# Second attention with heads: query and output matrices folded once, raw context as keys and values

### What is the reference?

```python
    def _L1_xattn_ref(value, key, query, Wv, Wk, Wq, Wo, bo):
        ...
        v = value.reshape(N, Lv, HEADS, HEAD_DIM)
        k = key.reshape(N, Lk, HEADS, HEAD_DIM)
        q = query.reshape(N, Lq, HEADS, HEAD_DIM)
        v = jnp.einsum('nlhd,ed->nlhe', v, Wv)
        k = jnp.einsum('nlhd,ed->nlhe', k, Wk)
        q = jnp.einsum('nlhd,ed->nlhe', q, Wq)
        energy = jnp.einsum('nqhd,nkhd->nhqk', q, k)
        attention = jax.nn.softmax(energy * EMBED ** (-0.5), axis=3)
        out = jnp.einsum('nhqk,nkhd->nqhd', attention, v).reshape(N, Lq, EMBED)
        return out @ Wo.T + bo
    ...
    x = x + jnp.tanh(g_xattn[1]) * _L1_xattn_ref(ctx_1024, ctx_1024, _layernorm(x, axis=-1), L1_xattn_Wv, L1_xattn_Wk, L1_xattn_Wq, L1_xattn_Wo, L1_xattn_bo)
```

### What was edited?

- `fold`, in `phase_experts(0)` between the last shared block and `norm_T(2)`: POOL spreads the three matrices to block-diagonal ones once (three products, behind the last scatter). PE turns the three; ACT copies them; PE multiplies query with key matrix (128x128) and value matrix with both halves of `Wo` (two of 128x256); ACT copies both results (`folded_query`, `folded_out`); PE goes on to `norm_T(2)` when both are there.
- In layer 1 there is no K product: POOL masks `ctxT` itself. Of the first two batches, group 0 is masked by POOL and group 1 by ACT, at the start of its program. There is no V product: SP loads each batch's context rows from memory into `ts`, and ACT copies them to the place of the values.
- Q is one product with `folded_query`, WO uses `folded_out`. `sel_r` and `sel` are kept from layer 0. POOL clears the values' room behind its first masks.
- K0, K1 and V no longer take part in the round of ACT's four PSUM banks.

```diff
+        own_block = [attw[:, 1, i, 0, 0:P] for i in range(3)]
+        own_block_T = attw[:, 1, 0:3, 1, 0:P]
+        folded_query, folded_out = attw[:, 1, 0, 0, P:2 * P], attw[:, 1, 2]
...
-                    if b is not None:
+                    if b is not None and (l == 0 or kind not in ("K0", "K1", "V")):
                         no = d_no if kind in ("TOK0", "TOK1", "WO") else a_no
...
+                    if l == 1:
+                        for b in range(NBATCH):
+                            wait(sp, v_in, b)
+                            sp.dma_start(ts[:, :, :], a["ctx"][b * SEQ:(b + 1) * SEQ].rearrange("(t p) d -> p t d", p=P)).then_inc(ld_v, 16)
...
-                    if l == 1:
-                        for i in range(3):
-                            for m in range(KD):
-                                ins = pool.tensor_tensor(attw[:, slot, i, m, m * P:(m + 1) * P].rearrange("p (j c) -> p j c", c=HD),
...
-                        ins.then_inc(wbd, 1)
...
                     def masked_keys(b, g):
                         blk = b // 2
-                        pool.wait_ge(a_free, a_no[f"K{g}", b] + 1)
+                        if l == 0:
+                            pool.wait_ge(a_free, a_no[f"K{g}", b] + 1)
+                        source = kT[:, g, :] if l == 0 else ctxT[:, g, blk * BLK:(blk + 1) * BLK]
                         if blk >= 2:
                             pool.wait_ge(a_full, a_no["ST", 2 * (blk - 2) + 1, 15] + 1)
...
-                            if b is not None:
+                            if b is not None and not (l == 1 and b == 0 and g == 1):
                                 masked_keys(b, g)
+                            if l == 1 and b == 0 and g == 1:
+                                value_rooms()
...
+                            act.wait_ge(ld_v, 16 * (b + 1))
+                            act.activation(room, ts[:, :, :].rearrange("p t (h c) -> p (t h) c", c=HD), ACT.Identity).then_inc(v_in, 1)
...
+                    if l == 1:
+                        for e in range(2):
+                            act.activation(kmb[0][:, e, 1, :], ctxT[:, 1, 0:BLK], ACT.Identity, scale=sel[:, H + e:H + e + 1]).then_inc(km_in, 1)
...
-                            if b is not None:
+                            if b is not None and l == 0:
                                 keep_keys(b, m)
...
+                    if l == 0:
+                        dve.tensor_reduce(sel_r[:, 0:H], ident[:, :].rearrange("p (j h) -> p h j", h=H), AXX, ALU.max)
...
+                            ins = pe.matmul(ps[:, bank, :], folded_query, src[:, m, tok], start=True, stop=True)
...
-                    if l == 1:
-                        pe.wait_ge(wbd, 1)
-                    pe.wait_ge(consts, 1)
+                    if l == 0:
+                        pe.wait_ge(consts, 1)
...
                         b = due("V", unit)
-                        if b is not None:
+                        if b is not None and l == 0:
                             values(b)
...
+                    def fold():
+                        pe.wait_ge(wbd, 1)
+                        pe.wait_ge(xT_in, 4)
+                        for i in range(3):
+                            ins = pe.transpose(ps[:, 6, i * P:(i + 1) * P], own_block[i], ident[:, :])
+                        ins.then_inc(fold_full, 1)
+                        pe.wait_ge(ld_att[1], 16)
+                        pe.wait_ge(fold_in, 1)
+                        turned = [own_block_T[:, i, :] for i in range(3)]
+                        pe.matmul(ps[:, 6, 3 * P:4 * P], turned[0], turned[1], start=True, stop=True)
+                        for k in range(KD):
+                            ins = pe.matmul(ps[:, 7, k * D:(k + 1) * D], turned[2], attw[:, 1, 3, k, :], start=True, stop=True)
+                        ins.then_inc(fold_full, 1)
+                        pe.wait_ge(fold_in, 3)
...
+                        if shared and blk == 2:
+                            fold()
                         norm_T(blk)
```

More of the change, by code:

```diff
@@ L481, in phase_heads @@
             scale = HD ** -0.5 if l == 0 else D ** -0.5
-            wq, wk, wv, wo = (attw[:, slot, i] for i in range(4))
+            if l == 0:
+                wq, wk, wv, wo = (attw[:, slot, i] for i in range(4))
+            else:
+                wo = folded_out
             bo = rowsA[:, 1 if l == 0 else 0, :]
-            parts = (lambda m: list(range(KD))) if l == 0 else (lambda m: [m])
             n = f"L{l}a_"
@@ L653, in keep_keys @@
                             act.wait_ge(km_in, 4 * blk)
-                        bias = col("L0_bk", m) if l == 0 else 0.0
-                        act.activation(kT[:, m, :], ps[:, a_bank(f"K{m}", b), :], ACT.Identity, bias=bias).then_inc(a_free, 1)
+                        act.activation(kT[:, m, :], ps[:, a_bank(f"K{m}", b), :], ACT.Identity, bias=col("L0_bk", m)).then_inc(a_free, 1)
                     def keep_queries(b, m):
@@ L672, in keep_values @@
                             act.wait_ge(v_zero, 2)
-                        act.activation(va[b % 2][:, :, :, 0:HD].rearrange("p t h c -> p (t h) c"),
-                                       ps[:, a_bank("V", b), :].rearrange("p (n c) -> p n c", c=HD), ACT.Identity).then_inc(a_free, 1)
+                        room = va[b % 2][:, :, :, 0:HD].rearrange("p t h c -> p (t h) c")
+                        if l == 0:
+                            act.wait_ge(a_full, a_no["V", b] + 1)
+                            act.activation(room, ps[:, a_bank("V", b), :].rearrange("p (n c) -> p n c", c=HD), ACT.Identity).then_inc(a_free, 1)
+                        else:
+                            act.wait_ge(ld_v, 16 * (b + 1))
+                            act.activation(room, ts[:, :, :].rearrange("p t (h c) -> p (t h) c", c=HD), ACT.Identity).then_inc(v_in, 1)
                     def keep_sums(b, g):
@@ L839, in project @@
                         blk = b // 2
-                        for k in parts(m):
-                            ins = pe.matmul(ps[:, bank, :], w[:, k, m * P:(m + 1) * P], src[:, k, blk * BLK:(blk + 1) * BLK],
-                                            start=(k == parts(m)[0]), stop=(k == parts(m)[-1]))
+                        tok = slice(blk * BLK, (blk + 1) * BLK)
+                        if l == 0:
+                            for k in range(KD):
+                                ins = pe.matmul(ps[:, bank, :], w[:, k, m * P:(m + 1) * P], src[:, k, tok], start=(k == 0), stop=(k == KD - 1))
+                        else:
+                            ins = pe.matmul(ps[:, bank, :], folded_query, src[:, m, tok], start=True, stop=True)
                         ins.then_inc(a_full, 1)
@@ L856, in values @@
                             for k in range(KD):
[L857 to L861 removed]
+                                ins = pe.matmul(ps[:, bank, t * D:(t + 1) * D], ctxT[:, k, tok], wv[:, k, :], start=(k == 0), stop=(k == KD - 1))
                         ins.then_inc(a_full, 1)
@@ L869, in attend @@
                             pe.wait_ge(a_free, a_no["ST", b, 8 * g + 7] + 1)
-                        pe.wait_ge(a_free, a_no["V", b] + 1)
+                        if l == 0:
+                            pe.wait_ge(a_free, a_no["V", b] + 1)
+                        else:
+                            pe.wait_ge(v_in, b + 1)
                         for half in range(2):
```

42 lines of the change are left out of this document (25 added, 17 removed).

### What does the profiler show before the change?

One profiled execution on the slowest core, in us unless ns is written; L12 is line 12 of the kernel. 1 busy time (PEld: TensorE's weight loads), 2 busy tenths in 40 slices (PEclk: granted clock), 3 DMA queues, 4 the chain that ended last, 5 costly groups with the idle time before them and its releaser, 6 DMA issues. The chain is left out here.

```text
span 1615.0 us, 29206 instructions
## 1 busy us (share of the span) xinstructions
PE 1413.2 (88%) x9657; PEld 1137.9 (70%) x9658; DVE 699.5 (43%) x2244; ACT 654.9 (41%) x1469; POOL 490.8 (30%) x556
## 2 busy tenths in 40 slices
PE   5999979999999999699997899957587898777598
PEld 3666756799999986467775789955366777545487
DVE  4666725200000006267762500035753564558575
ACT  3354533244444442146563244433334444323352
POOL 4356530122222210223322022215327633121330
PEclk9799988999999999779998999977799999888799
DMA  8500006366665633000002755630036874010000
GB/s 279 158 2 1 2 1 215 119 208 195 202 206 190 207 128 104 0 1 2 1 2 67 237 162 201 205 102 1 0 150 211 274 221 142 1 52 1 1 26 26
DMA packets 111951, 173.75 MB, mean 108 GB/s; under 512 B 20427, under 2 KB 88669, under 8 KB 111337
## 3 DMA queue, kind: packets, MB, share of 16 engines
q1 hardware_dynamic: 101679, 144.26, 28.0%
q0 software_dynamic: 10176, 28.24, 4.9%
HBM read 133.06 MB, written 39.35 MB: 107 GB/s over the span
## 5 line engine op out<-in xcount | busy, mean ns | idle before, releaser
L1416 ACT ACTIVATE kT<-ps,b_sb 128x128 f32<-128x128 f32 x312 | 114.6, 367 | 155.9 <-PE ps L1525 134.8
L704 ACT ACTIVATE wbuf<-ps 128x512 f32<-128x512 f32 (+1 forms) x256 | 123.3, 543 | 87.4 <-PE ps L942 86.9
L1525 PEld LDWEIGHTS ps<-qT,wbuf 128*128 128x128 f32 x1248 | 145.4, 192 | 3.9 <-issue 1.9
L1525 PE MATMUL ps<-qT,wbuf 128*128 128x128 f32 x1248 | 145.7, 275 | 1.7 <-issue 1.7
L1535 PE MATMUL ps<-L0f_second,kT 128*128 x624 | 141.1, 379 | 0.0
L274 POOL TENSOR_TENSOR sm<-sm,mhalf 128x4 f32<-128x4 f32 (+1 forms) x40 | 45.0, 1125 | 294.7 <-DVE sm L269 294.7
L1535 PEld LDWEIGHTS ps<-L0f_second,kT 128*128 128x128 f32 x624 | 115.6, 190 | 14.1
L942 PE MATMUL ps<-nmT_r,sel_r 32*128 32x256 f32 (+1 forms) x512 | 109.6, 427 | 0.0
L747 DVE CUSTOM_DVE_ANT_0 ps<-ps,ts 128x128 f32<-128x128 f32 (+1 forms) x256 | 83.1, 389 | 46.4 <-PE ps L918 46.4
L750 DVE TENSOR_REDUCE nmax<-ps 128x2 f32<-128x512 f32 x128 | 80.3, 682 | 49.2 <-PE ps L918 49.1
L352 ACT ACTIVATE xnT<-ps 128x512 f32<-128x512 f32 x64 | 36.4, 595 | 131.8 <-PE ps L329 62.9
(11 more groups left out here) (444 smaller groups left out, 3184.8 us busy)
## 6 DMA issues: line engine op xcount, KB each, us to landing
wbuf<-in_L_w SPq DMA_DIRECT2D x66, 1024.0 KB, 9.9
tree_rows<-rt SPq DMA_DIRECT2D x3, 3151.0 KB, 23.1
prob<-tree_rows SPq DMA_DIRECT2D x69, 137.0 KB
tree_outputs<-probT SPq DMA_DIRECT2D x69, 128.0 KB
L0f_second<-in_L_w SPq DMA_DIRECT2D x8, 1024.0 KB, 11.6
ts<-in_L_b SPq DMA_DIRECT2D x58, 128.0 KB, 2.9
wbuf<-in_L_rec SPq DMA_DIRECT2D x3, 2048.0 KB, 10.5
expert_rows<-vbuf SPq DMA_DIRECT2D x2, 2048.0 KB, 10.3
```

The costliest lines, as they stand in the source:

```text
L704: act.activation(PT[:, k, :, q0:], ps[:, a_bank("ST", b, k), :].rearrange("p (h s) -> p h s", h=2)[:, :, q0:], ACT.Exp, scale=scale).then_ ...
L1416: act.activation(hs[:, f, :], hidden(f), func, bias=b1_sb[:, v, f:f + 1]).then_inc(h_in, 1)
L1525: ins = pe.matmul(hidden(f), first[v][:, kk, f * P:(f + 1) * P], xgT[:, kk, :], start=(kk == 0), stop=(kk == KD - 1))
```

### How fast was the old version?

| what | us |
|---|---|
| median of 3 runs | 1611.55 (1608.13 to 1616.25) |
| the profiled execution | 1616.99 |
| its span, first to last instruction | 1615.0 |
| PE busy in the span | 1413.2 (88%) |
| DVE, ACT, POOL busy | 699.5, 654.9, 490.8 |
| phase of the change: first instruction to the next phase's first | 670.4 to 878.7 |

### Faster or slower?

New time over old: 0.9851, so faster.

The changed kernel takes 1589.2 us (median), where the kernel before took 1612.2 beside it: a ratio of 0.9851, 95% interval 0.9831 to 0.9870. That is 23.0 us less, where the forecast was 18.3 less: 1593 in a range of 1586 to 1603. The time lies in the range, but at the place of rival (a), and as in that rival the clock rose ahead of Q(2).

The account below looks back on a forecast made before the run. PE was taken to bound the rounds (busy 136.6 of 140 us), after a start on POOL and a stretch on DVE. Savings of 7.1 + 0.4 + 5.4 + 5.4 = 18.3 us gave 1593.3 against the median; range 1586 to 1603.

Parts of the forecast that it names:

- rival (a): First round: the clock rises during units 10 to 12 without K(2); -4.8 in place of -0.4, 1589 us; chance 0.12.
- Step 1: Start of the second attention: without six spreadings and K, scores start at 674.8 and not 681.87; -7.1 us.
- Step 2: First round: K(2) and V(0) go, but units 11, 12 and Q(2) run at the low clock; -0.4 us.
- Step 3: Two rounds with K(4) and K(6): K and V leave PE, POOL starts earlier; 2.7 a round, -5.4 us.
- Step 4: Five other rounds of the second attention: V leaves PE, 1.08 us each; -5.4 us.
- rival (c): Rounds: DVE takes PE's place as the bound, so cuts on PE there give nothing; 1604 us, chance 0.08.
- Step 5: Fold on PE ahead of norm_T(2): 4.3 us, hidden under PE's 5.99 us wait for DVE's norm; 0.
- rival (d): Fold ahead of norm_T(2): not hidden, so projections are moved and not removed; +4.3 us, 1598, chance 0.06.
- (b): First round: Q(2) doesn't lift the clock, units 13 to 16 run at half speed; +5.0 us, 1598, chance 0.18.
- (e): Rounds behind unit 12: the clock stays down without K and V; 1638 us if until 755; chance 0.04.

Follow-up runs that it names:

- before_again: The kernel before, unchanged, run once more to see where its clock rises; 1615.0 us.
- after_again: The changed kernel, unchanged, run once more to see whether its clock rises early again; 1590.0 us, ratio interval 0.9852–0.9898.
- k_back: Changed kernel with K's product, its copy and the unfolded Q matrix back for batches 2 to 7; 1595.7 us.
- v_back: Changed kernel with V a product on PE again and the unfolded output matrix, contexts not loaded as values; 1595.2 us.
- fold_last: Changed kernel with the fold moved behind the last norm_T, so no wait of PE for the norm covers it; 1593.4 us.
- start_early: Changed kernel with the first Q product and all four first masks, on POOL, moved ahead of the phase; 1587.7 us.
- fill_rows: Changed kernel with batch 0's 32-row score products made a second time into banks nobody reads; 1585.3 us.
- early_fill: start_early with batch 0's 32-row score products made a second time into banks nobody reads; 1587.2 us.
- early_fill_warm: early_fill with ten useless products of 128 rows by 512 columns behind the last norm_T, ahead of the phase; 1585.2 us.

### Why was the prediction right, and where it was wrong?

Summed over the phase, from its start to ACT's last copy, the traces show 206.9 us before (670.41 to 877.34) and 184.7 after (667.72 to 852.38): -22.3, where the sum said -18.3. The profiled executions differ by 26.2; 2.7 of the rest lie ahead of the phase, where the change only adds the fold and where the end differs between executions anyhow (the phases start at 666.9 to 669.1 in the runs with that start, and at 668.4 in before_again), and 1.2 behind it.

- **Step 1, start: -7.1 forecast, -6.9 measured.** It went as worked out: Q at the low clock, POOL and ACT's masks in time, ACT's second copy last. Not foreseen, and with no term in the sum: the first scores ran at 2.4 GHz before the clock fell (1.14 us for eight records in place of 2.09), and S to NMT(0) lost 1.1 us (14.01 to 12.93).
- **Step 2, first round: -0.4 forecast, -4.15 measured** (-5.1 in after_again). This is the step that failed. It read "it went up behind K(2)" as "K(2) lifted it", and priced units 11 and 12 and Q(2) at the low clock. k_back has K(2) at the same place, and the clock is up before it. So a succession was taken for a cause: K(2) isn't needed, and whether it had a part in the kernel before isn't shown. Of the 9 us at 1.2 GHz that were held against rival (a), K(2) itself takes 3.7, so they say less of S and ST products than was read; and the 0.26 and 0.40 us a record at one clock show that a full busy column doesn't tell how full PE is. Rival (a), given 0.12, is what happened, with -4.8 and 1589; how near its size comes depends on where the clock rises, 3.6 or 6.8 us behind NMT(0). Of the 5.1 us in after_again K(2) is worth 1.5 (k_back) and V(0) 0.9 (v_back); the other 2.7 go with a clock that rose earlier than in the kernel before.
- **Step 3, K(4) and K(6): -5.4 forecast, -5.1 measured** (22.54 to 20.00, 23.00 to 20.45). The size is right; its make-up isn't quite. K alone is worth 2.4 (PE's 1.8 and 0.6 that fit POOL's chain), and V only what is left.
- **Step 4, V in five rounds: -5.4 forecast, -5.0 measured** (1.08, 1.00, 0.98, 1.10 in four rounds, 0.88 behind NMT(7)). v_back gives it back, 1.0 to 1.1 a round. The waits of NMT for DVE did not grow, so rival (c) falls; the changed kernel, 702 to 842, waits (sum, times, longest):

```profile
PE ps L871 <- DVE nm_r L779: 2.2, 5, 0.5
```

- **Step 5, the fold: 0 forecast, 0 measured.** It took 3.3 us in place of 4.3 (654.69 to 657.98), under DVE's norm; rival (d) falls with fold_last's +3.05. Behind the last `norm_T` it cost 1.9 us less than its length, for a reason that the prediction didn't see: POOL's 7.5 us between the phases cover part of it.
- **Rivals (b) and (e)** needed a clock that stays down. It was up ahead of Q(2) in every traced execution of a kernel without K, and the changed kernel has it at 2.4 GHz from 692 to 830.

Open is why the kernel before kept 1.2 GHz for 9.2 us behind NMT(0), twice, while k_back, which runs the same products from NMT(0) to K(2), was up after 3.6. The two differ in what lies ahead: in the kernel before PE waited 2.95 us for the first scores and made eight records in 2.09 us, in k_back 0.78 and 1.14. Such a slow start alone doesn't do it, since start_early has it too (2.09, and 13.99 us to NMT(0) as in the kernel before) and was up after 7.2, without K(2) between. What counts stays open. The Trainium skill ("TensorE: Matmul & The Clock Gate", section "What's actually happening") says that activity releases the throttle; the runs with doubled products agree, and no run here explains the 9.2 us.

### What carries over to other kernels?

A clock that rises behind an instruction need not rise because of it: before a change that removes the instruction is priced, see when the clock rises in several traces, and don't trust a full busy column at the low clock, since an engine paced by another one looks just as full. Where DVE paces PE at 1.2 GHz, useless small products into a spare bank can shorten the stretch, if they fit into the gaps; the large ones here didn't fit. And before work is moved ahead of a change of phase, see which engine's end sets that change: here POOL's last instruction counts, not the last instruction of all.

### What did the runs show of the hardware and was not expected?

- With useless 32-row products, as many as the useful ones, the clock stayed at 2.4 GHz for all of batch 0's scores (fill_rows) and came up some 4 us behind the first score where it stood at 1.2 (early_fill); S to NMT(1) as a whole lost 2.8 to 3.8 us by it (24.95 in fill_rows, 28.72 and 27.71 in the changed kernel).
- The change of phase (the semaphores cleared, then a barrier, L114) took 7.46 to 7.52 us from POOL's last work in twelve executions with four different ends of the phase ahead, while ACT's or PE's last work could end 1.5 and 1.1 us ahead of the next phase (fold_last, early_fill_warm). Which part of it takes the time isn't shown.
- The moment at which the clock rose behind NMT(0) differed between executions of one kernel: 6.8 and 3.6 us in the changed kernel, 5.9 to 7.4 in the first attention, which is the same in all fourteen traces.
- A `norm_T` after 0.9 to 1.9 us of waiting took 1.09 us, after 2.59 us of waiting 1.97: the granted clock was 1.00 in the first and 0.50 in the second.
